# Prologue of a gated cross-attention kernel: four groups of work put in another order

## The chip, the cores and the metric

One core of one Trainium2 chip runs the kernel. Its engines are TensorE (PE; PEld is its weight load), VectorE (DVE), ScalarE (ACT), GpSimd (POOL) and SyncE (SP), which issues every DMA here. The metric is the device time of one execution, in microseconds.

## The reference, cut to what matters

```
x = x + tanh(g_xattn) * attention(layernorm(x), ctx, ctx)      # 16 heads of 32, 64 keys for each batch
x = x + tanh(g_ffn) * (round_and_clip(layernorm(x) / s) * s @ (ternary - 1).T + bias)
# attention: q = xn @ Wq + bq; k = ctx @ Wk + bk; v = ctx @ Wv + bv
#            softmax(q k / sqrt(32)) v @ Wo + bo
# x: 8 batches of 1024 rows of 512, f32; ctx: 8 x 64 x 256; act_scale s is a scalar
```

## The kernel before, in words

The 8192 rows are cut into 16 groups of 512 (four tiles of 128 rows), two groups for each batch. Every f32 operand of a product is split into a high and a low f16 half, and a product is three matmuls (high by high, high by low, low by high). Each engine has its own program, written out by hand, and runs it in order; semaphores tie the programs together. SP has one queue: a wait in it holds every DMA behind it.

Work on a group goes over several steps. In step s, group s has its scores, probabilities and values, group s + 1 its queries, group s + 2 its normalising and transposes, and group s - 1 its output projection and its second half, the feed-forward. `step` is the same on every engine for steps 1 to 14; ahead of it stands the prologue, which this change touches, with group 0 alone, the weights and the keys and values of all batches.

The prologue by engine:

- SP loads the first group, the context and the weights wk, wq, wv, the small vectors (the last is bias_b), then wt (the ternary weight) and wo, 1 MB each. `transpose_xn(g, slot)` then issues two transposing DMAs of the high and low halves of normalised x, one for tiles 0 and 1 and one for 2 and 3, each after POOL's low halves (semaphore xn_split). It loads x of group 2, places the keys of batch 0 in kb_hi (`move_keys`), and the queries of group 0 (`move_queries`: first the part q_hilo, later q_max, for chunk pairs n = 0 and 1, each after low_qT of DVE, semaphore qT_ready). The transposes of group 1 stand between n = 0 and n = 1. The values are collected (v_all) and placed, and step 0 loads res, transposes group 2 and places the queries of group 1.
- POOL builds the two selectors in kb_lo (affine_select; they pick the row maximum of a head in the second score matmul), subtracts the high half from normalised x (`low_xn`, for each tile), and clears q_max.
- ACT normalises tile by tile (`normalise`, `high_xn`). It may write tile t only after POOL's low half of tile t - 2, since xn has two buffers. After tile 3 of group 0 it makes wq_hi in four pieces, then the high halves of the keys, wv_hi, group 1, and between the tiles of group 1 the high halves of the queries (`high_qT`).
- DVE makes the low halves of the weights (`low_weight`), statistics (`stats1`), low halves of keys, values and queries (`low_kv`, `low_qT`), converts wt to bf16, takes the row maxima of the scores (`row_max`), spreads the transposed maxima into q_max (`spread_max`), and folds bv Wo into bo_b, which POOL adds to x.
- PE projects keys, the queries of group 0, values, transposes wt, projects group 1's queries in four chunks (`project_q`), computes the scores for the maxima (`score_for_max`), projects bv (`project_bv`), transposes the maxima, and computes the scores again with the maximum subtracted (`score`).

What ties the change to the rest: wt's conversion stands on DVE between low_qT(0,0) and low_qT(0,1):

```
low_qT(0, 0)
dve.wait_ge(wv_hi_ready, 1)
low_weight(wv_lo, wv32, wv_hi).then_inc(wv_ready, 1)
dve.wait_ge(wt_loaded, 16)
V.tensor_scalar(wtb, wt32, -1.0, None, ALU.add).then_inc(wtb_ready, 1)
low_qT(0, 1)
```

and the first score of a step waits for all its queries:

```
if t == 0 and has(s - 1):
    pe.wait_ge(q_placed, Q_MOVES * (s + 1))
```

Of the kernel before, what the change touches and what calls it, by code (L numbers as in the profile page):

```python
# [29 lines left out]
P = 128  # L30
# [5 lines left out]
T = GT // P  # L36
G = B * L // GT
GPB = L // GT
C = D // P
# [37 lines left out]
def build(nc, x, ctx_in, g_x, g_f, wq, bq, wk, bk, wv, bv, wo, bo, wt, bias, act_scale, out):  # L77
    x_g = x.rearrange("b (g p t) d -> (b g) p t d", g=GPB, p=P)
    out_g = out.rearrange("b (g p t) d -> (b g) p t d", g=GPB, p=P)

    with ExitStack() as ctx:
# [152 lines left out]
        def _(sp):  # L234
# [18 lines left out]
            sp.dma_start(wt32, wt.rearrange("(k p) n -> p k n", p=P)).then_inc(wt_loaded, 16)  # L253
            sp.dma_start(wo32, wo.rearrange("(k p) n -> p k n", p=P)).then_inc(wo_loaded, 16)
# [4 lines left out]
            def transpose_xn(g, slot):  # L259
                for n in range(2):  # L260
                    sp.wait_ge(xn_split, T * g + 2 * n + 2)
                    sp.sem_inc(split_seen, 1)
                    tiles = slice(2 * n, 2 * n + 2)
                    sp.dma_start(xnT[:, slot, tiles, :, :, :].rearrange("p t h c n -> p (t h c) n"),  # L264
                                 xn_hilo[:, tiles, :, :].rearrange("p t h d -> p (t h d)"),
                                 transpose=True).then_inc(xnT_ready, 16)
# [67 lines left out]
            transpose_xn(0, 0)  # L334
            sp.wait_ge(xn_ready, T)
# [6 lines left out]
            for n in range(2):  # L342
# [3 lines left out]
                if n == 0:  # L346
                    transpose_xn(1, 1)
                    sp.wait_ge(xn_ready, 2 * T)
                    sp.dma_start(x_in[:, 1, :, :], x_g[3]).then_inc(x_loaded[1], 16)
# [37 lines left out]
        def _(pe):  # L387
# [202 lines left out]
            project_q(1, 0, 1, 0)  # L590
# [4 lines left out]
            score_for_max(0, 0, 0, 1)  # L595
            score_for_max(0, 0, 0, 2)
            score_for_max(0, 0, 0, 3)
            pe.wait_ge(wt_ready, 2)
            project_bv()
            project_q(1, 0, 1, 1, range(0, C // 2))  # L600
            transpose_max(0)
            project_q(1, 0, 1, 1, range(C // 2, C))
# [234 lines left out]
        def _(dve):  # L837
# [211 lines left out]
            for t in range(T):  # L1049
                row_max(0, t)  # L1050
            dve.wait_ge(bv_projected, 1)
# [3 lines left out]
            for c in range(C):  # L1055
                spread_max(0, c)
            low_qT(1, 0)
            low_qT(1, 1)
# [66 lines left out]
        def _(pool):  # L1125
# [77 lines left out]
            gp.tensor_scalar(wk_hi, wk32, WSCALE, None, ALU.mult).then_inc(wk_hi_ready, 1)  # L1203
            for bank in range(2):
# [4 lines left out]
            for t in range(T):  # L1209
                low_xn(0, t)  # L1210
# [59 lines left out]
```

## Time and profile before

| what | value |
|---|---|
| median of 3 runs | 665.53 us (663.15 to 665.7) |
| profiled execution, its own time | 666.51 us |
| its span, first to last instruction | 664.7 us |
| mean granted clock of TensorE | 0.97 |
| PE busy | 588.5 us, 89% of the span |
| DVE, POOL, ACT busy | 500.9, 416.1, 399.0 us |
| DMA | 110.40 MB, mean 166 GB/s |

A granted clock of 1 is 2.4 GHz, 0.5 is 1.2 GHz. A busy share is a mean over the prologue, fourteen like steps and the end, which have different limits; so a stretch is read from its own rows. "Idle before" is the time an engine stood idle ahead of a row, with what ended it.

### The profile page before, as it was taken

To read this page: it belongs to the slowest core of one execution; us is meant where nothing else is said; L and a number is where in the kernel's file an instruction comes from. 1 tells how busy PE (TensorE), PEld (TensorE's weight loads), DVE (VectorE), ACT (ScalarE), POOL (GpSimd) and SP (SyncE) were. 2 spreads that over 40 slices of the span, in tenths; PEclk is the share of its full clock that TensorE was granted. 3 is DMA by queue.
4 is the path that set the end of the run, shared out by engine and by line. 5 is a ranking of instruction groups with operands and counts; after the bars stand their busy time and mean duration, and the time that the engine had idled before them with its cause. 6 is when DMAs were issued, how large, how long until landed. Compare 5 with 4: busy or idle time off the path is not lost.

```text
span 664.7 us, 12255 instructions
## 1 busy us (share of the span) xinstructions
PE 588.5 (89%) x4471; PEld 315.1 (47%) x4500; DVE 500.9 (75%) x1086; ACT 399.0 (60%) x614; POOL 416.1 (63%) x339
## 2 busy tenths in 40 slices
PE   2395899999999999999999999999999999999494
PEld 1143364545455554645454554546454545545251
DVE  4575677878878787878788787878787786768464
ACT  2665658474756668584747576685847475462740
POOL 7432456849394866768493948667684939183663
PEclk9797999999999999999999999999999999999797
DMA  8959874777758577767577577967676665443004
GB/s 294 232 129 212 171 205 100 220 132 182 206 128 249 117 223 146 244 106 216 138 184 204 129 223 152 232 127 243 108 215 139 185 145 127 136 114 141 17 17 158
DMA packets 170875, 110.40 MB, mean 166 GB/s; under 512 B 136000, under 2 KB 162112, under 8 KB 164928
## 3 DMA queue, kind: packets, MB, share of 16 engines
q1 hardware_dynamic: 170816, 109.62, 64.8%
q8 instruction: 36, 0.59, 0.4%
q14 instruction: 23, 0.19, 0.1%
HBM read 38.80 MB, written 16.78 MB: 84 GB/s over the span
## 4 chain that ended last, share of the span: by engine, by line
PE 34%; DVE 24%; ACT 21%; issue 10%; POOL 5%; SPq 3%; DMA 3%; DVEq 0%; POOLq 0%; ACTq 0%
PE ps_proj L391 21%; ACT pT_hi L694 8%; ACT p L692 7%; DVE res L923 4%; PE ps_score L423 4%; DVE res L887 3%; DVE pT_lo L864 3%; DVE nmax L881 3%; ACT qT_hi L675 3%; PE ps_tr L476 3%; POOL res L1161 2%; SPq L264 2%; PE ps_proj L500 2%; DVE qT_lo L876 2%; DVE a L908 2%
## 5 line engine op out<-in xcount | busy, mean ns | idle before, releaser
L391 PE MATMUL ps_proj<-xnT,wq_hi 128*128 128x512 f16 x512 | 153.5, 382 | 13.3 <-DMA xnT<-xn_hilo 13.0
L1150 POOL TENSOR_TENSOR pT_lo<-p,pT_hi 128x1024 f16<-128x1024 f32 x48 | 101.6, 2130 | 38.1 <-ACT pT_hi L694 38.0
L656 ACT ACTIVATE attT_hi<-ps_tr 128x512 f16<-128x512 f32 x64 | 38.0, 597 | 135.8 <-PE ps_tr L476 135.8
L1139 POOL TENSOR_TENSOR xn_hilo<-xn,xn_hilo 128x512 f16<-128x512 f32 x64 | 73.9, 1163 | 47.3 <-ACT xn_hilo L656 47.3
L391 PE MATMUL ps_proj<-wo_hi,attT_hi 128*128 128x512 f16 x256 | 97.2, 380 | 5.1 <-DVE attT_lo L939 5.1
L1135 POOL TENSOR_TENSOR rstd<-ve,half 128x2 f32<-128x2 f32 x32 | 22.5, 703 | 120.5 <-DVE ve L898 120.5
L391 PE MATMUL ps_proj<-xnT,wq_lo 128*128 128x512 f16 x256 | 97.5, 381 | 0.0
L391 PE MATMUL ps_proj<-wo_lo,attT_hi 128*128 128x512 f16 x256 | 97.0, 379 | 0.0
L391 PE MATMUL ps_proj<-wo_hi,attT_lo 128*128 128x512 f16 x256 | 97.0, 379 | 0.0
L1161 POOL TENSOR_TENSOR res<-res,bias_b 128x512 f32<-128x512 f32 x64 | 79.5, 1276 | 10.9 <-DVE pT_lo L864 10.9
L391 PEld LDWEIGHTS ps_proj<-xnT,wq_hi 128*128 128x128 f16 x512 | 48.8, 98 | 72.9 <-issue 14.8
L881 DVE TENSOR_REDUCE nmax<-ps_score 128x16 bf16<-128x1024 f32 x64 | 77.6, 1216 | 6.4 <-PE ps_score L423 6.4
L876 DVE SCALAR_TENSOR_TENSOR qT_lo<-ps_proj,bqk,qT_hi 128x512 f16<-128x512 f32 x64 | 47.7, 747 | 42.9 <-ACT qT_hi L675 42.9
L1157 POOL TENSOR_TENSOR res<-res,bo_b 128x512 f32<-128x512 f32 x64 | 79.5, 1276 | 0.0
L500 PE MATMUL ps_proj<-wt_T,yqT 128*128 128x512 bf16 x227 | 60.7, 389 | 16.7 <-DVE qT_lo L876 10.2
L699 ACT ACTIVATE y<-res,nmean 128x512 f32<-128x512 f32 x64 | 46.1, 721 | 40.2 <-DVE nmean L893 40.2
L692 ACT ACTIVATE p<-ps_score 128x1024 f32<-128x1024 f32 x64 | 66.6, 1041 | 3.1 <-PE ps_score L446 2.6
L887 DVE SCALAR_TENSOR_TENSOR res<-ps_proj,consts,res 128x512 f32<-128x512 f32 x64 | 47.9, 749 | 26.5 <-PE ps_proj L391 26.2
L710 ACT ACTIVATE ps_tr<-res,nb,a 128x512 f32<-128x512 f32 x64 | 50.9, 799 | 28.2 <-DVE nb L912 26.9
L694 ACT ACTIVATE pT_hi<-ps_score 128x1024 f16<-128x1024 f32 x64 | 66.9, 1046 | 0.0
L462 PE MATMUL ps_score<-vb_hi,pT_hi 128*128 128x66 f16 x512 | 55.0, 196 | 13.1 <-DVE pT_lo L864 12.8
L462 PEld LDWEIGHTS ps_score<-vb_hi,pT_hi 128*128 128x128 f16 x512 | 48.5, 98 | 25.6 <-issue 20.2
(99 smaller groups left out, 1234.1 us busy)
## 6 DMA issues: line engine op xcount, KB each, us to landing
res<-in_x SPq DMA_DIRECT2D x16, 1024.0 KB, 6.0
x_in<-in_x SPq DMA_DIRECT2D x15, 1024.0 KB, 6.9
out_x<-res SPq DMA_DIRECT2D x15, 1024.0 KB, 4.8
q_hilo<-qT_hi SPq DMA_DIRECT2D x64, 128.0 KB, 2.4
q_hilo<-qT_lo SPq DMA_DIRECT2D x64, 128.0 KB, 2.4
q_max<-qT_hi SPq DMA_DIRECT2D x64, 128.0 KB, 2.4
x_in<-in_x SPq DMA_DIRECT2D x2, 512.0 KB, 4.9
y<-in_L_xattn_Wq SPq DMA_DIRECT2D x1, 1024.0 KB, 7.9
```

The source lines that it names most:

```text
L391: last = pe.matmul(dst, lhsT, rhs, start=k0 and n == 0, stop=k1 and n == len(pairs) - 1)
L462: pe.matmul(dst, pT_hi[:, p, ts], vb_hi[bank][:, p, :], start=True, stop=False)
L500: last = pe.matmul(ps_proj[:, t % 2, :], yqT[:, t, k, :], wt_T[:, k, :], start=k == 0, stop=k == C - 1)
L692: nc.scalar.activation(p32[:, c % 2, :], ps_score[:, c % 2, :], ACT.Exp, scale=SM_SCALE, bias=PSCALE_LN).then_inc(p32_ready, 1)
L694: nc.scalar.activation(pT_hi[:, 2 * c:2 * c + 2, :].rearrange("p a n -> p (a n)"), ps_score[:, c % 2, :], ACT.Exp, scale=SM_SCALE, bias=PS ...
L876: V.scalar_tensor_tensor(out=qT_lo[:, c, :], in0=ps_proj[:, c % 2, :], scalar=bqk16[:, 0, c:c + 1], in1=qT_hi[:, c, :], op0=ALU.add, op1=A ...
L881: V.tensor_reduce(nmax[:, t, :], ps_score[:, t % 2, :].rearrange("p (h k) -> p h k", k=KEYS), AX_X, ALU.max, negate=True).then_inc(max_rea ...
L887: V.scalar_tensor_tensor(out=res[:, slot, t, :], in0=ps_proj[:, t % 2, :], scalar=consts[:, 0:1], in1=res[:, slot, t, :], op0=ALU.mult, op ...
L1139: gp.tensor_tensor(xn_hilo[:, t, 1, :], xn[:, t % 2, :], xn_hilo[:, t, 0, :], ALU.subtract).then_inc(xn_split, 1)
L1150: gp.tensor_tensor(pT_lo[:, 2 * c:2 * c + 2, :].rearrange("p a n -> p (a n)"), p32[:, c % 2, :], pT_hi[:, 2 * c:2 * c + 2, :].rearrange("p ...
L1157: gp.tensor_tensor(res[:, slot, t, :], res[:, slot, t, :], bo_b[:, :], ALU.add).then_inc(res_biased, 1)
L1161: gp.tensor_tensor(res[:, slot, t, :], res[:, slot, t, :], bias_b[:, :], ALU.add).then_inc(x1_biased, 1)
```

## The change

Four edits, all of them in the prologue. SP issues the loads of wt and wo behind the two transposes of group 0 instead of ahead of them. POOL makes the four low halves of group 0 ahead of the two selectors. SP issues the first transposing half of group 1 behind the queries n = 0, as before, but the queries n = 1 ahead of the second half and of the load of x for group 3. PE interleaves the scores for the maxima with the query chunks 0 and 1 of group 1 and transposes the maxima ahead of project_bv; DVE spreads the maxima and makes low_qT(1,0) and low_qT(1,1) ahead of the two steps that make bo_b.

```diff
--- before.py
+++ after.py
@@ -250,14 +250,12 @@
                              (bo_b[:, :], bo.rearrange("(a b) -> a b", a=1).partition_broadcast(P)),
                              (bias_b[:, :], bias.rearrange("(a b) -> a b", a=1).partition_broadcast(P))):
                 sp.dma_start(dst, src).then_inc(small_loaded, 16)
-            sp.dma_start(wt32, wt.rearrange("(k p) n -> p k n", p=P)).then_inc(wt_loaded, 16)
-            sp.dma_start(wo32, wo.rearrange("(k p) n -> p k n", p=P)).then_inc(wo_loaded, 16)
 
             for slot in range(2):
                 sp.sem_inc(out_stored[slot], 16)
 
-            def transpose_xn(g, slot):
-                for n in range(2):
+            def transpose_xn(g, slot, halves=(0, 1)):
+                for n in halves:
                     sp.wait_ge(xn_split, T * g + 2 * n + 2)
                     sp.sem_inc(split_seen, 1)
                     tiles = slice(2 * n, 2 * n + 2)
@@ -332,6 +330,8 @@
                     sp.dma_start(out_g[s - 1], res[:, 1 - slot, :, :]).then_inc(out_stored[1 - slot], 16)
 
             transpose_xn(0, 0)
+            sp.dma_start(wt32, wt.rearrange("(k p) n -> p k n", p=P)).then_inc(wt_loaded, 16)
+            sp.dma_start(wo32, wo.rearrange("(k p) n -> p k n", p=P)).then_inc(wo_loaded, 16)
             sp.wait_ge(xn_ready, T)
             sp.dma_start(x_in[:, 0, :, :], x_g[2]).then_inc(x_loaded[0], 16)
             sp.wait_ge(zeroed, 6)
@@ -343,10 +343,9 @@
                 sp.wait_ge(qT_ready, 2 * n + 2)
                 for part in QUERY_PARTS[0:2]:
                     move_queries(*part, n, q_first[0])
-                if n == 0:
-                    transpose_xn(1, 1)
-                    sp.wait_ge(xn_ready, 2 * T)
-                    sp.dma_start(x_in[:, 1, :, :], x_g[3]).then_inc(x_loaded[1], 16)
+                transpose_xn(1, 1, (n,))
+            sp.wait_ge(xn_ready, 2 * T)
+            sp.dma_start(x_in[:, 1, :, :], x_g[3]).then_inc(x_loaded[1], 16)
             move_keys(*key_parts(0)[2], 0, kb_first[1])
             for n in range(2):
                 move_queries(*QUERY_PARTS[2], n, q_first[1])
@@ -587,19 +586,18 @@
             transpose_wt(0)
             transpose_wt(1)
 
-            project_q(1, 0, 1, 0)
             pe.wait_ge(kv_split, C + B // 2)
             pe.wait_ge(kb_first[0], K_HI_MOVES)
             pe.wait_ge(q_first[0], Q_HILO_MOVES)
             score_for_max(0, 0, 0, 0)
             score_for_max(0, 0, 0, 1)
+            project_q(1, 0, 1, 0)
             score_for_max(0, 0, 0, 2)
             score_for_max(0, 0, 0, 3)
+            project_q(1, 0, 1, 1)
             pe.wait_ge(wt_ready, 2)
+            transpose_max(0)
             project_bv()
-            project_q(1, 0, 1, 1, range(0, C // 2))
-            transpose_max(0)
-            project_q(1, 0, 1, 1, range(C // 2, C))
             pe.wait_ge(q_first[1], Q_MOVES - Q_HILO_MOVES)
             pe.wait_ge(kb_first[1], K_MOVES - K_HI_MOVES)
             score(0, 0, 0)
@@ -1048,14 +1046,14 @@
             V.tensor_scalar(bias_b[:, :], bias_b[:, :], gate[:, 1:2], None, ALU.mult).then_inc(bias_ready, 1)
             for t in range(T):
                 row_max(0, t)
+            for c in range(C):
+                spread_max(0, c)
+            low_qT(1, 0)
+            low_qT(1, 1)
             dve.wait_ge(bv_projected, 1)
             link(V.scalar_tensor_tensor(out=bo_b[:, :], in0=ps_tr[:, 1, :], scalar=1.0 / WSCALE, in1=bo_b[:, :],
                                         op0=ALU.mult, op1=ALU.add))
             V.tensor_scalar(bo_b[:, :], bo_b[:, :], gate[:, 0:1], None, ALU.mult).then_inc(biases_ready, 1)
-            for c in range(C):
-                spread_max(0, c)
-            low_qT(1, 0)
-            low_qT(1, 1)
             for t in range(T):
                 stats1(2, 1, t)
             variance(3)
@@ -1201,13 +1199,13 @@
             rsqrt1(0, 0)
             pool.wait_ge(wk_loaded, 16)
             gp.tensor_scalar(wk_hi, wk32, WSCALE, None, ALU.mult).then_inc(wk_hi_ready, 1)
+            for t in range(T):
+                low_xn(0, t)
             for bank in range(2):
                 selector = kb_lo[bank].rearrange("p a (h k) -> p a h k", h=2)
                 gp.affine_select(out=selector, in_=selector, compare_op=ALU.not_equal, fill=SSCALE, base=-64,
                                  pattern=[[-2, PAIRS], [-1, 2], [0, KEYS]],
                                  channel_multiplier=1).then_inc(masks_ready, 1)
-            for t in range(T):
-                low_xn(0, t)
             gp.memset(q_max[:, :, :].rearrange("p a n -> p (a n)").bitcast(F32), 0.0).then_inc(zeroed, 1)
             rsqrt1(1, 1)
             for t in range(T):
```

## Rows read from the trace of the kernel before

**Rows 1.** Waits of PE, 130 to 600 us: us in total, times, longest.
```profile
PE ps_proj L500 <- DVE qT_lo L876: 9.4, 13, 0.7
```

**Rows 2.** Chain that ended last, first 120 us: start, us, what.
```profile
18.54 9.07 SPq L264
...
27.73 4.22 DMA xnT<-xn_hilo
...
32.09 4.17 PE ps_proj L391 x12
...
52.50 7.90 DMA q_hilo<-qT_lo
...
72.71 0.22 PE ps_score L445
...
74.44 2.59 PE ps_proj L391 x12
```

**Rows 3.** Line 1206, selectors: ns min/median/max, first and last start.
```profile
L1206 POOL TENSOR_SCALAR_AFFINE_SELECT kb_lo<-kb_lo x2: 1158/1688/2217, 12.9 to 15.0; 128x1024 f16<-128x1024 f16 x2
```

**Rows 4.** Timeline of POOL: start, us, what, idle before.
```profile
16.17 2.26 POOL L1139 TENSOR_TENSOR xn_hilo<-xn,xn_hilo 128x512 f16<-128x512 f32 x2
...
20.28 1.16 POOL L1139 TENSOR_TENSOR xn_hilo<-xn,xn_hilo 128x512 f16<-128x512 f32 x1 [0.21 <-ACT xn_hilo L656]
```

**Rows 5.** Timeline of SP's queue: start, us of issue, what.
```profile
9.00 0.43 SPq L252 DMA_DIRECT2D bias_b<-in_L_ffn_bias  x1
...
11.60 0.51 SPq L254 DMA_DIRECT2D att<-in_L_xattn_Wo  x1
18.54 11.08 SPq L264 DMA_TRANSPOSE xnT<-xn_hilo  x2
...
30.79 5.28 SPq L300 DMA_DIRECT2D kb_hi<-kT_hi  x8
41.67 1.34 SPq L287 DMA_DIRECT2D q_hilo<-qT_hi  x2
...
44.93 4.51 SPq L264 DMA_TRANSPOSE xnT<-xn_hilo  x2
...
70.26 8.48 SPq L264 DMA_TRANSPOSE xnT<-xn_hilo  x2
...
86.53 1.27 SPq L287 DMA_DIRECT2D q_max<-qT_hi  x2
```

**Rows 6.** DMA issues of the whole run: count, size, median us to landing.
```profile
q_max<-qT_hi SPq DMA_DIRECT2D x64, 128.0 KB, 2.4
...
att<-in_L_xattn_Wo SPq DMA_DIRECT2D x1, 1024.0 KB, 16.1
...
bias_b<-in_L_ffn_bias SPq DMA_DIRECT2D x1, 256.0 KB, 13.5
```

**Rows 7.** Timeline of ACT.
```profile
28.67 0.82 ACT L664 ACTIVATE xn<-x_in,nb,rstd 128x512 f32<-128x512 f32 x1 [3.14 <-DVE nb L871]
...
63.26 0.69 ACT L675 ACTIVATE qT_hi<-ps_proj,bqk 128x512 f16<-128x512 f32 x1 [5.52 <-DMA q_max<-qT_hi]
```

**Rows 8.** Timeline of DVE.
```profile
37.00 0.75 DVE L876 SCALAR_TENSOR_TENSOR qT_lo<-ps_proj,bqk,qT_hi 128x512 f16<-128x512 f32 x1 [6.39 <-ACT qT_hi L675]
...
38.80 2.18 DVE L1026 TENSOR_SCALAR yqT<-pT_hi 128x2048 bf16<-128x2048 int32 x1
...
69.73 0.69 DVE L1052 SCALAR_TENSOR_TENSOR bo_b<-ps_tr,bo_b 128x512 f32<-128x512 f32 x1 [3.43 <-PE ps_tr L391]
...
81.90 1.24 DVE L864 TENSOR_TENSOR pT_lo<-p,pT_hi 128x1024 f16<-128x1024 f32 x1 [1.39 <-ACT pT_hi L694]
```

**Rows 9.** Waits of SP, first 90 us: us in total, times, longest.
```profile
SPq L278 <- DVE qT_lo L876: 1.1, 1, 1.1
```

**Rows 10.** Timeline of PE, 80 to 100 us.
```profile
91.33 0.61 PE L423 MATMUL ps_score<-kb_hi,q_hilo 128*128 128x128 f16 x8 [0.33 <-issue]
```

**Rows 11.** Busy time by stretch; PEclk is the granted clock.
```profile
core 0: us, PE busy (x) PEld busy (x) DVE busy (x) ACT busy (x) POOL busy (x), PEclk, DMA share, GB/s
...
24.00:25.00 1.00, 0.00 (x0) 0.00 (x0) 1.00 (x3) 1.00 (x3) 0.00 (x0) 0.86 0.66 256
```

## Prediction

> **What bounds the kernel now.** I read the waits of PE first, then the chain that ended last over the first 120 us, then the timelines of POOL, SP, DVE and ACT under that chain. In the steady state PE waits for DVE alone: the largest of four such waits is 9.4 us in 13 steps, all four are on DVE, and none is on a transfer [rows 1]. A step there repeats, so what the prologue gains or loses is carried to the end as it is. The prologue is another matter: the reader is to see in its chain one instruction of SP, the issue of the first transpose, lasting 9.07 us, then 4.22 us until the second half has landed, and only then PE's first projection at 32.09; later 7.90 us go to the landing of the last q_hilo move [rows 2].
>
> I call "shift" the time by which a point comes earlier than before.
>
> **Selectors behind the low halves.** The two selectors start at 12.9 and last 1.158 and 2.217 us [rows 3]; the first two low halves follow from 16.17, and the first transpose is issued at 18.54 [rows 4, 5]. Put ahead, the low halves start at 12.9 and end 2.26 later: the first transpose can be issued at 15.2, and the fourth low half (done at 21.44) ends at 18.1, ACT's normalising being held by POOL. Shift 3.3. The selectors then run from 18.1, beside wq_lo on DVE, and their only other reader, the key moves, comes at 28. So their price is what they do to wq_lo: nothing, or two selectors at 1.158 us, 2.3 us. wq_lo itself can start 3.3 earlier, its inputs coming from ACT behind the fourth high half. Nearest row: the selector that ran beside DVE's wk_lo was the one that took 2.217, 1.06 more than the other. I take 1.0 for DVE, so wq_lo and the second group's statistics shift by 2.3, with 1.0 and 3.3 as ends.
>
> The Trainium skill (SBUF — State Buffer, Who interferes with whom) says that a VectorE instruction with two inputs in SBUF, as wq_lo has, contends with a GpSimd one that reads SBUF, and that one of the two then waits for the whole of the other. By that rule wq_lo would pay up to the 2.3 and the sum below would be 6.9 in place of 8.2; without it 9.2. The stretched selector agrees with such a contention, which speaks against this part of the change.
>
> **Weight loads behind the first transposes.** wo is issued at 11.60 and lands 16.1 later, at 27.7 [rows 5, 6]. The first transpose's issue ends at 18.54 + 9.07 = 27.61: the same moment. Where a 1 MB load stands right ahead (from 70.26) two transposes take 8.48 us to issue, where none does (44.93) they take 4.51 [rows 5]. So I read the 9.07 as the transpose held behind the weights. With both weights gone, what is ahead is the small loads: the last, bias_b, is issued at 9.00 and lands 13.5 later, at 22.5. Early bound: nothing holds, the second half is issued at 18.1 and lands 4.22 later, at 22.4. Late bound: held to 22.5, landing at 26.8. I take the middle, 24.5, for PE's first projection (before 32.09).
>
> The Trainium skill (DMA: Bandwidth & Descriptors, rules for kernel authors) says a transpose next to ordinary DMAs needs nothing; that is about correctness, and if it were also so for time, the 9.07 would be the transpose's own and the second rival below would hold, at 660.8. The trace disagrees, with 4.51 against 8.48.
>
> **What is late next: ACT and DVE.** ACT reaches the second group's first normalising at 28.67, held by DVE [rows 7]; with the shift of 2.3 that is 26.4. Four ACT steps of the two first tiles (an estimate from 0.82 for that row and the same for the others with their overlap: 2.8) bring it to 29.2, qT_hi adds 0.75: low_qT(0,0) starts at 29.95 instead of 37.00 [rows 8], and PE, done with its first column by 24.5 + 2.6 = 27.1, doesn't hold it. Behind it on DVE stand the low half of wv, the conversion of wt (38.80, 2.18 us) and low_qT(0,1), after which SP goes on at 41.67: from 37.00 that is 4.67. So SP's first query moves come at 34.6, shift 7.0. Ends: 8.0 if the selectors cost nothing; 5.3 with the late transpose (26.8 + 4.17 for twelve matmuls at half clock + 0.7 = 31.7 for low_qT(0,0)).
>
> The moved loads keep a cover: wt must land before DVE wants it, at 31.8, and it is issued at 20 to 25. In front of the key moves there are now wt, wo and the third x load; the moves issue in 5.28 us [rows 5], from 28.4 (keys' low halves, shift 2.3) to 33.7, still ahead of 34.6. If the loads come later than 31.8, each us costs one us in low_qT(0,1), which stands behind wt's conversion.
>
> **Queries between halves.** Once its first query moves are issued, SP waits in the prologue for landings, which shift with its own issues, and 1.1 us for DVE's qT_lo in place_queries [rows 9]. The work between is the same in another order, so SP keeps its shift of 7.0. The last query moves now stand behind one transpose half instead of two and a 1 MB load: issued at about 42.5, landed at 45.5 (before 60.4, 7.90 after issue). So maxima can start 15 us early.
>
> **Maxima between the q chunks, bo_b later.** PE's order becomes scores 0 and 1, q chunk 0, scores 2 and 3, q chunk 1. The chunk waits for the second group's second half, at 48; all of this is done by 54.1. Next comes ACT's high_qT(1,0), held until the q_max moves land: 63.26 [rows 7], shift 7.0, so 56.3. The maxima, transposed in time, then spread at once, where before they were behind bo_b on DVE (69.73, after 3.43 us idle [rows 8]). With 0.7 for high_qT and 1.2 (an estimate from such ACT and DVE rows) for the spread's first part, score(0,0,0) moves from 72.7 [rows 2] to 58.2: shift 14.5. bo_b's two steps (0.69 and an estimate of as much again) move between low_qT(1,1) and the next statistics; cover is DVE's 1.39 us idle before the last low probabilities at 81.90 [rows 8]. Cost nothing; without the cover 1.4.
>
> **Where the 14.5 stops.** Step 1's first score waits for all queries of step 1. Before, SP's last q_max move is issued by 86.53 + 1.27 = 87.8, lands some 1.8 later (2.4 after its start, 0.6 of it issue), and PE arrives at 91.33, later than that [rows 5, 6, 10]. Now PE arrives at 76.8, but SP, with its 7.0 and the 1.1 us wait gone, ends at 79.7, landing 81.5. SP in step 0 has the values, the res load and the 8.48 us of transposes behind it, and can't go faster. Shift that passes into the steady state: 91.33 - 81.5 = 9.8. PE stands empty about 5 us there, as it did ahead of 24 to 25 us, where the granted clock fell [rows 11]; twelve matmuls after such a gap took 4.17 instead of 2.59 [rows 2], so I charge 1.6. **Sum:** 9.8 - 1.6 = 8.2 us. The profiled execution took 666.51 us (span 664.7), so 658.3; it is 1.0 above the median shown (665.53), hence **657.3**. Its own range: 10.8 with neither selector price nor clock price (654.7), 5.5 with late transposes and weights one us late (660.0).
>
> **Rivals.**
> 1. SP is not what stops it: place_queries finds its transposes free sooner and the whole 14.5 arrives: 651. For it: nothing in the rows but the 15 us of the scores; against: 8.48 with a load ahead. Chance 0.08.
> 2. The change doesn't free the transpose: its 9.07 is its own, as the first of the run. Then it is issued from 15.2 to 24.3, the second half lands 4.22 after 24.4 at 28.6, and at half clock low_qT(0,0) starts at 28.6 + 4.17 + 0.7 = 33.5: shift 3.5 in place of 7.0, and 8.2 becomes 4.7: 660.8. For it: it is the first transpose of the run. Against it: 27.61 beside 27.7. Chance 0.07.
> 3. The other side: wt late. It is now issued near 23; if it took the 16.1 of wo again it would land at 39, about where DVE converted it before (38.80), and SP's shift is gone: with the 1.1 and the 1.6, about 666, no change. From there each us of wt is one us of the end, so slower by over 0.5% (3.3 us, about what a measurement of this kernel can tell from no change) begins at a landing near 42, 19 us from issue, longer than the longest in the trace, wo's 16.1. For it: three loads of 1 MB in a row behind two transposes, where one transpose already took 9.07 with loads ahead; against it: nothing but the small loads then stands ahead of them. Chance 0.10 for 662 and above, 0.04 of it slower.
>
> My forecast has 0.75. Faster: 0.75, 0.08 and 0.07, less 0.05 for several prices at their bad ends, 0.85; same 0.06 + 0.05 = 0.11; slower 0.04. The range runs from 652 to 662.5: it leaves out rival 1 and most of rival 3, under 2 in 10.
>
> **What would show it.** The first transpose issued near 15.2, its issue ending by 22.5, PE's projection at 22.4 to 26.8; query moves at 34.6; first scores near 45.5; q_max landing near 56; a gap of PE of about 5 us before the first score of step 1 with q_hilo or q_max as releaser and a lower granted clock behind it; after it equal steps. The prediction is wrong if the transpose's issue still takes 9 us, if DVE waits for wt, or if that gap isn't there.

## The result, and the profile after

The changed kernel took 661.95 us (median of 7 executions, 660.05 to 663.71), the kernel before 665.99 beside it: ratio 0.9935, interval 0.9921 to 0.9948, a gain of 4.0 us by the medians. Faster, as forecast, but with half of the 8.2 that the forecast gave, and 4.7 us above its 657.3. The profiled execution took 660.05 (span 658.3), where the forecast for it was 658.3; it is the lowest of its seven. So the miss has two parts: 1.75 us that the profile can explain, and the larger one, 2.9 us, between the profiled execution and the median: the median lies 1.9 above that execution, where the forecast had put it 1.0 below.

The lines of SP's queue that answer to [rows 5] (start, us of issue, what):

```profile
15.95 5.79 SPq L262 DMA_TRANSPOSE xnT<-xn_hilo  x2
...
30.03 5.26 SPq L298 DMA_DIRECT2D kb_hi<-kT_hi  x8
36.18 1.34 SPq L285 DMA_DIRECT2D q_hilo<-qT_hi  x2
...
64.28 7.62 SPq L262 DMA_TRANSPOSE xnT<-xn_hilo  x2
...
80.38 1.27 SPq L285 DMA_DIRECT2D q_max<-qT_hi  x2
```

The first transposes no longer stand 11.08 us in SP's queue but 5.79, and the first query moves come 5.5 us earlier (41.67 before). The group that stands behind step 0's 1 MB load still takes 7.62.

POOL, answering to [rows 3, 4]; its first row is wk_hi, under the buffer's name attT_lo, which the change doesn't touch:

```profile
9.68 2.78 POOL L1201 TENSOR_SCALAR attT_lo<-pT_lo 128x1024 f16<-128x1024 f32 x1
12.54 3.31 POOL L1137 TENSOR_TENSOR xn_hilo<-xn,xn_hilo 128x512 f16<-128x512 f32 x2
...
17.69 1.16 POOL L1137 TENSOR_TENSOR xn_hilo<-xn,xn_hilo 128x512 f16<-128x512 f32 x1 [0.21 <-ACT xn_hilo L654]
18.80 3.18 POOL L1206 TENSOR_SCALAR_AFFINE_SELECT kb_lo<-kb_lo 128x1024 f16<-128x1024 f16 x2
```

DVE, answering to [rows 8], with wq_lo and the second group's statistics (st):

```profile
12.50 1.22 DVE L995 SCALAR_TENSOR_TENSOR attT_lo<-pT_lo,attT_lo 128x1024 f16<-128x1024 f32 x1 [0.31 <-POOL attT_lo L1201]
...
18.16 4.95 DVE L995 SCALAR_TENSOR_TENSOR wq_lo<-y,wq_hi 128x512 f16<-128x512 f32 x4 [3.40 <-ACT wq_hi L654]
23.04 2.46 DVE L858 BATCH_NORM_STATS2 st<-x_in 128x6 f32<-128x512 f32 x4
...
31.51 0.75 DVE L874 SCALAR_TENSOR_TENSOR qT_lo<-ps_proj,bqk,qT_hi 128x512 f16<-128x512 f32 x1 [1.57 <-ACT qT_hi L673]
```

wk_hi, wq_lo and the statistics in the kernel before:

```profile
10.01 2.78 POOL L1203 TENSOR_SCALAR attT_lo<-pT_lo 128x1024 f16<-128x1024 f32 x1
...
20.75 3.04 DVE L997 SCALAR_TENSOR_TENSOR wq_lo<-y,wq_hi 128x512 f16<-128x512 f32 x4 [5.64 <-ACT wq_hi L656]
...
23.71 2.46 DVE L860 BATCH_NORM_STATS2 st<-x_in 128x6 f32<-128x512 f32 x4
```

The reader is to see two stretched groups. The first pair of low halves, which now runs beside wk_lo (here under the buffer's name attT_lo, at 12.50), takes 3.31 us where it took 2.26; wq_lo, which now runs beside the selectors, takes 4.95 where it took 3.04. And 0.33 us of the earlier starts on POOL and DVE stood there ahead of the change's first step, since wk_hi starts at 9.68 and not at 10.01; over all the profiles it starts between these two, whichever parts of the change are in (10.01 with the selectors ahead, below).

ACT, answering to [rows 7]:

```profile
28.00 0.81 ACT L662 ACTIVATE xn<-x_in,nb,rstd 128x512 f32<-128x512 f32 x1 [4.89 <-DVE nb L869]
...
56.43 0.69 ACT L673 ACTIVATE qT_hi<-ps_proj,bqk 128x512 f16<-128x512 f32 x1 [2.32 <-DMA q_max<-qT_hi]
```

The chain that ended last, answering to [rows 2, 10]:

```profile
44.98 4.36 DMA xnT<-xn_hilo
...
49.48 4.24 PE ps_proj L390 x12
...
54.62 2.59 PE ps_proj L390 x12
...
57.53 2.70 PE ps_tr L390 x12
60.22 0.22 PE ps_score L444
...
75.75 2.76 PE ps_proj L390 x12
78.52 5.05 issue
83.56 1.01 PE ps_score L422 x8
```

Before, PE came to step 1 at 91.33 and had all queries there; now it comes at 78.52 and stands empty for 5.05 us, until the queries that SP issued up to 80.38 + 1.27 = 81.65 have landed. (The profile puts the gap down to "issue", not to a transfer; that it is the queries follows from the program, which waits for q_placed there, and from the run with the load of res moved, below.) Behind that gap its clock is at the lower level, as the stretches show (PEclk is the granted clock, here 0.50, that is 1.2 GHz; the gap at 49 us has the same):

```profile
49.00:51.00 2.00, 1.52 (x4) 0.58 (x5) 2.00 (x2) 1.60 (x3) 0.93 (x1) 0.53 0.74 254
...
84.00:86.00 2.00, 2.00 (x18) 1.94 (x16) 1.22 (x1) 0.53 (x1) 0.00 (x0) 0.50 1.01 426
```

The steady state is the same. Stores of out_x, one for each step, in the kernel before and then in the changed one (count, ns, first and last start):

```profile
L332 SPq DMA_DIRECT2D out_x<-res x14: 358/360/369, 126.0 to 600.8; - x14
```

```profile
L330 SPq DMA_DIRECT2D out_x<-res x14: 357/358/365, 119.7 to 594.3; - x14
```

Thirteen steps lie between the first store and the last: 474.8 us before, 474.6 after. The first store comes 6.3 us earlier, and that, with 0.2 us of steps, is the 6.46 us by which the profiled execution is shorter (666.51 - 660.05). So all of the gain was made in the prologue and carried to the end as it was.

### The profile page after: what moved, and what is told of

Its sections match the earlier page's. It is cut to its first block, busy times and chain, and to the rows that moved or that the text cites. A ratio compares the mean times of both kernels' runs of the same rounds, so it can differ in the third digit from the quotient of the medians.

```text
span 658.3 us, 12285 instructions
## 1 busy us (share of the span) xinstructions
PE 592.5 (90%) x4500; PEld 315.2 (48%) x4500; DVE 500.1 (76%) x1086; ACT 398.2 (60%) x614; POOL 417.3 (63%) x339
## 4 chain that ended last, share of the span: by engine, by line
PE 34%; DVE 25%; ACT 22%; issue 11%; POOL 5%; DMA 1%; SPq 1%; DVEq 0%; POOLq 0%; ACTq 0%
PE ps_proj L390 21%; ACT pT_hi L692 8%; ACT p L690 7%; DVE res L921 4%; PE ps_score L422 4%; DVE res L885 3%; DVE pT_lo L862 3%; PE ps_tr L475 3%; ACT qT_hi L673 3%; POOL res L1159 2%; DVE nmax L879 2%; PE ps_proj L499 2%; DVE qT_lo L874 2%; DVE a L906 2%; ACT y L697 2%
## 5 line engine op out<-in xcount | busy, mean ns | idle before, releaser
L1137 POOL TENSOR_TENSOR xn_hilo<-xn,xn_hilo 128x512 f16<-128x512 f32 x64 | 75.4, 1188 | 50.0 <-ACT xn_hilo L654 49.9
L499 PE MATMUL ps_proj<-wt_T,yqT 128*128 128x512 bf16 x256 | 67.2, 389 | 12.5 <-DVE qT_lo L874 6.9
```

Source lines behind the costliest of these rows:

```text
L499: last = pe.matmul(ps_proj[:, t % 2, :], yqT[:, t, k, :], wt_T[:, k, :], start=k == 0, stop=k == C - 1)
L1137: gp.tensor_tensor(xn_hilo[:, t, 1, :], xn[:, t % 2, :], xn_hilo[:, t, 0, :], ALU.subtract).then_inc(xn_split, 1)
```

## The experiments

Each kernel is told by its difference from the changed one, where nothing else is said. For each I read where step 1's first score starts, since the span less that start hardly moves: 573.4 in the kernel before (664.7 - 91.3), 574.7 in the changed one (658.3 - 83.6). The difference, 1.3, goes with the lowered clock behind the gap: the four profiles whose granted clock is at 0.50 behind that gap have 574.7 to 575.2, the ten where it stays at 1.00 have 572.6 to 573.9, by the means 1.7 apart. The clock can also fall ahead of step 1, where PE takes up the probabilities times the values (apply_v) after a wait of 2 to 3 us: where it falls there, in six profiles, PE needs 8.4 to 8.6 us from there to the end of its work ahead of step 1's first score, and 7.6 where it doesn't, as in the kernel before and in the changed one.

**The changed kernel unaltered, and with the selectors ahead of the low halves.** The second edit:

```diff
-            for t in range(T):
-                low_xn(0, t)
             for bank in range(2):
                 ...
                                  channel_multiplier=1).then_inc(masks_ready, 1)
+            for t in range(T):
+                low_xn(0, t)
```

> The changed kernel once more, unaltered, for a second profile and more times: its seven times lay from 660.05 to 663.71 us while those of the kernel before lay closer together, and the profiled one was the fastest. Theory: the prologue always makes the same waits, and what differs between executions is where TensorE's granted clock falls and rises around its two gaps (ahead of group 1's first query chunk, and ahead of the first score of step 1), at most 2 us; median again 662, ratio 0.994. Rival: landings of transfers differ, then the gap ahead of step 1's first score itself differs by 2 us or more from the 5.0 us of the first profile.

Measured: 659.96 (657.69 to 661.52), ratio 0.9906, interval 0.9888 to 0.9924, span 658.4. The second profile has the same waits, but PE comes to step 1 at 79.55, 1.0 later, and waits 3.69 instead of 5.05; the first score starts at 83.24, 0.3 earlier. The stretch at the lower clock that lies at 24 to 28 us in the first profile lies at 32 to 37 here. So the rival of that run, a gap that differs by 2 us, didn't come. The same kernel thus has medians 2 us apart in two sets of 7 and 6 executions. The ratios' intervals only just meet, at 0.992, which is a gain of about 5 us; what is below 2 us between two medians I read from the profiles.

> The changed kernel with the two selectors ahead of the low halves again, as before the change. Theory: the selectors beside wq_lo on VectorE cost most of what the earlier low halves brought there (wq_lo 4.95 us in the changed kernel, 3.04 before), so undoing this part loses little: low halves from 16.2, wq_lo from 20.7 in 3.0 us, statistics 0.6 us later than in the changed kernel, SyncE's first query moves at 36.8 in place of 36.2, end 0.6 us later, 662.6. Rival: the part is worth the 3.3 us by which the low halves come earlier, since it frees the first transpose: end 665.

Measured: 662.32 (660.54 to 663.58), ratio 0.9947, interval 0.993 to 0.9963. DVE in this kernel:

```profile
20.75 3.04 DVE L995 SCALAR_TENSOR_TENSOR wq_lo<-y,wq_hi 128x512 f16<-128x512 f32 x4 [5.64 <-ACT wq_hi L654]
23.71 2.46 DVE L858 BATCH_NORM_STATS2 st<-x_in 128x6 f32<-128x512 f32 x4
```

This is the control for the selectors' step. With them ahead, the statistics start at 23.71; with them behind, at 23.04. That part moved the statistics by 0.67 us at most, where the prediction had 2.3: wq_lo starts 2.6 earlier, and 1.9 of it is lost by its own 4.95 in place of 3.04. POOL's wk_hi starts at 10.01 here, as before the change, so 0.33 of the 0.67 isn't the part's. At the end the part's worth stays open: the spans are 0.4 to 0.5 apart, the median is 2.4 above that of the unaltered kernel beside it and 0.4 above that of the first set, and the transposes behind the load of res happened to take 9.33 us to issue here.

**Selectors last, with the clearing of q_max beside wq_lo in their place.**

```diff
             for t in range(T):
                 low_xn(0, t)
+            gp.memset(q_max[:, :, :].rearrange("p a n -> p (a n)").bitcast(F32), 0.0).then_inc(zeroed, 1)
             for bank in range(2):
                 ...
-            gp.memset(q_max[:, :, :].rearrange("p a n -> p (a n)").bitcast(F32), 0.0).then_inc(zeroed, 1)
             rsqrt1(1, 1)
```

> The changed kernel with the clearing of q_max ahead of the two selectors on GpSimd, so that the selectors run behind most of wq_lo. Theory: wq_lo takes 3.0 to 3.4 us in place of 4.95, the second group's statistics come 1.6 to 1.9 us earlier, so do SyncE's query moves (34.5) and the last q_max move (80.0), and the end: 660.2. Rival: the end is set by something else than this path (TensorE's clock, landings): 662, no difference from the changed kernel.

Measured: 659.39 (657.88 to 660.68), ratio 0.9899, interval 0.988 to 0.9917; span 656.1, 2.3 below the unaltered kernel's. POOL and then DVE:

```profile
18.89 1.80 POOL L1204 MEMSET q_max<- 128x2048 f32 x1
20.65 2.80 POOL L1207 TENSOR_SCALAR_AFFINE_SELECT kb_lo<-kb_lo 128x1024 f16<-128x1024 f16 x2
```

```profile
18.27 3.04 DVE L995 SCALAR_TENSOR_TENSOR wq_lo<-y,wq_hi 128x512 f16<-128x512 f32 x4 [3.40 <-ACT wq_hi L654]
21.22 2.46 DVE L858 BATCH_NORM_STATS2 st<-x_in 128x6 f32<-128x512 f32 x4
```

With the memset beside it wq_lo takes 3.04 us again, and the statistics start 1.8 us earlier, at 21.22. So the selectors, not POOL's being busy, stretched wq_lo. What wq_lo gains is passed on: SP's first query moves come at 34.36 (forecast for the change 34.6), and step 1's first score at 80.87 (forecast 81.5). The medians are only 0.6 apart, less than what they can tell. The Trainium skill (SBUF — State Buffer, Who interferes with whom) sets a VectorE instruction with two SBUF inputs against a GpSimd one that reads SBUF, not against one that only writes it; both rows agree, 4.95 beside the selectors and 3.04 beside the memset.

**Step 0's load of res ahead of the prologue's moves.** SP issues it behind the load of x for group 2 and not in step 0, right ahead of the transposes.

```diff
-                if has(s):
+                if has(s) and not (isinstance(s, int) and s == 0):
                 ...
             sp.dma_start(x_in[:, 0, :, :], x_g[2]).then_inc(x_loaded[0], 16)
+            sp.wait_ge(out_stored[0], 16)
+            sp.dma_start(res[:, 0, :, :], x_g[0]).then_inc(res_loaded[0], 16)
```

> The changed kernel with step 0's res load (1 MB) issued right behind the x load of group 2, in SyncE's idle time near 24 us, in place of right ahead of step 0's transposes. Theory: what stops the prologue's gain is SyncE's own work in step 0; without the load ahead the two transposes issue in 4.5 to 5 us in place of 7.6 and start 0.7 earlier, place_queries starts near 68.3, its second half near 73, the last q_max move lands near 79, TensorE's gap ahead of step 1's first score falls from 5.0 to 1 us and the clock stays up: 656.5. Rival: that gap has another cause (keys, or the scores' own inputs): it stays at 5 us, end 662.

Measured: 656.85 (656.2 to 658.03), ratio 0.9864, interval 0.9847 to 0.9881, span 654.4. SP's queue:

```profile
64.23 6.05 SPq L262 DMA_TRANSPOSE xnT<-xn_hilo  x2
...
77.42 1.26 SPq L285 DMA_DIRECT2D q_max<-qT_hi  x2
```

PE's wait ahead of step 1's first score (us in total, times, longest):

```profile
PE ps_score L424 <- issue: 0.3, 1, 0.3
```

The transposes take 6.05 us to issue in place of 7.62, the last query moves are issued 3.0 us earlier, PE's gap ahead of step 1 falls from 5.05 to 0.3, and the clock stays up behind it. PE itself comes 2.7 us later, at 81.2; 1.0 of that is the clock, which falls at apply_v here. So SP's queue did set the end of the prologue, and the load ahead of the transposes was part of its length. The expected time held, and so did the mechanism; that PE would come later was not expected, and hides part of what SP gained.

**Without the maxima part.** PE's and DVE's order of the scores for the maxima, project_bv, the query chunks and bo_b is put back to that of the kernel before.

```diff
+            project_q(1, 0, 1, 0)
             ...
             score_for_max(0, 0, 0, 1)
-            project_q(1, 0, 1, 0)
             score_for_max(0, 0, 0, 2)
             score_for_max(0, 0, 0, 3)
-            project_q(1, 0, 1, 1)
             pe.wait_ge(wt_ready, 2)
-            transpose_max(0)
             project_bv()
+            project_q(1, 0, 1, 1, range(0, C // 2))
+            transpose_max(0)
+            project_q(1, 0, 1, 1, range(C // 2, C))
             ...
```

> The changed kernel with TensorE's and VectorE's part undone: query chunk 0 ahead of the scores for the maxima, project_bv ahead of chunk 1 and the maxima's transpose, bo_b ahead of spread_max, as before the change. Theory: that part only brings TensorE earlier to a place where it waits for SyncE's queries of step 1. Undone, the first score after the maxima comes some 4 us later, TensorE's gap ahead of step 1's first score falls from 4 to 5 us to 0 to 1, the lowered clock behind it goes away, and the end stays where it is for the changed kernel or 1 us ahead of it: 660 (ratio to before 0.990 to 0.994). Rival: the part is worth its 4 us at the end too: 664.

Measured: 659.34 (659.01 to 662.94), ratio 0.9908, interval 0.9888 to 0.9927, span 657.2. PE's wait ahead of step 1's first score:

```profile
PE ps_score L422 <- issue: 0.8, 1, 0.8
```

PE comes to step 1 at 83.5, 5 us later (0.9 of it by the clock at apply_v), and waits 0.84 there instead of 5.05; the first score starts at 84.34. The part that moved PE most gains nothing at the end: what it saves, PE waits for SP, and without the wait the lowered clock behind it is not paid either.

**Only the weight loads moved**, everything else as before the change.

```diff
-            sp.dma_start(wt32, wt.rearrange("(k p) n -> p k n", p=P)).then_inc(wt_loaded, 16)
-            sp.dma_start(wo32, wo.rearrange("(k p) n -> p k n", p=P)).then_inc(wo_loaded, 16)
 ...
             transpose_xn(0, 0)
+            sp.dma_start(wt32, wt.rearrange("(k p) n -> p k n", p=P)).then_inc(wt_loaded, 16)
+            sp.dma_start(wo32, wo.rearrange("(k p) n -> p k n", p=P)).then_inc(wo_loaded, 16)
```

> The kernel before with one part of the change: the loads of wt and wo behind the two transposes of group 0. Theory: this part carries most of the gain. The transpose is still issued at 18.5, but its issue is not held to 27.6; the second half lands near 26, the projection takes 4.2 us at half clock, the first low half of the queries is then set by the second group's normalising, 32.2 in place of 37.0, and SyncE and TensorE both come 4.8 us earlier from there on: 661.1. Rival: the first transpose's 9 us are its own: lands at 32 as before, 665.9.

Measured: 660.39 (659.6 to 661.11), ratio 0.9914, interval 0.9901 to 0.9927, span 658.5. SP's queue:

```profile
18.29 5.03 SPq L262 DMA_TRANSPOSE xnT<-xn_hilo  x2
...
36.61 1.34 SPq L285 DMA_DIRECT2D q_hilo<-qT_hi  x2
```

The two transposes of [rows 5] take 5.03 us in place of 11.08, from nearly the same start. This part alone gives all that the four give together (spans 658.5 and 658.3). That settles the second rival, that the 9.07 us were the first transpose's own: they were the weight loads ahead of it.

**The transposes of group 2 ahead of the values.** The load of res stays in step 0.

```diff
             sp.sem_inc(q_placed, Q_MOVES)
+            transpose_xn(2, 0)
             sp.wait_ge(v_moved, 64)
 ...
-                if has(s + 2):
+                if has(s + 2) and not (isinstance(s, int) and s == 0):
                     transpose_xn(s + 2, slot)
```

> The changed kernel with the two transposes of group 2 issued ahead of SyncE's wait for the values (v_moved), in place of behind the placing of the values and the res load. Theory: SyncE's step 0 stops the gain; now the transposes issue from 57 to about 62 while SyncE would wait, the queries of step 1 follow the values and the res load near 66, their second half waits for VectorE's low_qT near 71.3 and the last lands at 77, ahead of TensorE's arrival at 78.5. The gap ahead of step 1's first score is gone, the clock stays up: 653.5. Rival: the values, placed later, hold TensorE at apply_v instead, and the gain is under 2 us: 658 or more.

Measured: 660.17 (659.35 to 661.22), ratio 0.9907, interval 0.9893 to 0.9922, span 659.4. My expectation missed. SP's queue, and then a wait of PE in the first 92 us (us in total, times, longest):

```profile
57.60 7.82 SPq L262 DMA_TRANSPOSE xnT<-xn_hilo  x2
65.47 1.28 SPq L304 DMA_DIRECT2D vb_hi<-v_all  x2
...
68.15 0.62 SPq L314 DMA_DIRECT2D res<-in_x  x1
...
76.36 1.26 SPq L285 DMA_DIRECT2D q_max<-qT_hi  x2
```

```profile
PE ps_score L462 <- DMA vb_lo<-v_all: 3.1, 1, 3.1
```

Two things ate what the queue had won (its last query moves are issued 4 us earlier). The transposes hold the values, which PE now waits 3.1 us for; as it waits 2.1 for DVE at the same place in the changed kernel, that costs 1.0. And the load of res stands right ahead of the query moves, which land late behind it. DMA issues from 60 to 90 us (KB each, median us to landing), where the same four take 3.0 in the changed kernel:

```profile
q_max<-qT_hi SPq DMA_DIRECT2D x4, 128.0 KB, 6.1
```

The load itself has landed by 75.4, ahead of the last moves' issue, so that these are late through what has piled up in the queue behind it is argued; the next run takes the load away. Step 1's first score starts at 84.49 with a gap of 5.3 us ahead of it, later than in the changed kernel.

**All three of these together** (selectors last, res early, transposes early).

> The changed kernel with three further moves: selectors behind the clearing of q_max, the res load of step 0 behind the x load of group 2, and the transposes of group 2 ahead of the wait for the values. Theory: with SyncE out of the way in step 0 the end follows TensorE's arrival at step 1, which comes 1.9 us earlier with wq_lo back at 3.0 us: 651.5, and the times of the executions lie closer together than the 3.7 us of the changed kernel. Rival: wq_lo doesn't matter once SyncE doesn't stop it: as the kernel with the transposes alone moved, 653.5.

Measured: 653.35 (652.71 to 654.26), ratio 0.9809, interval 0.9792 to 0.9825, span 651.0, 1.9 above what I expected. With the res load gone from between them, the query moves land in time (q_max in 2.7 us) and the early transposes pay. PE waits 2.15 us for the values, which is only 0.1 more than it waits there for DVE in the changed kernel.

**As the last, with only the first transposing half ahead of the values.**

```diff
             sp.sem_inc(q_placed, Q_MOVES)
-            transpose_xn(2, 0)
+            transpose_xn(2, 0, (0,))
             sp.wait_ge(v_moved, 64)
             place_values(0, 0)
+            transpose_xn(2, 0, (1,))
             step(0, 0, 0, 0)
```

> The kernel with all three moves, but of group 2's transposes only the first half is issued ahead of the wait for the values; the second goes behind their placing. Theory: in the kernel with all three moves apply_v waited 2.2 us for the last placed value; with only one half ahead the values are placed 3 us earlier, that wait goes, the second half still comes in time, and TensorE reaches step 1's first score 1.5 to 2 us earlier: 651.5. Rival: apply_v then waits for VectorE's last low probabilities, as in the kernel before, and the gain is under 0.5 us: 653.3.

Measured: 652.57 (651.89 to 654.32), ratio 0.9801, interval 0.9784 to 0.9818, span 650.3. SP's queue:

```profile
55.23 4.30 SPq L262 DMA_TRANSPOSE xnT<-xn_hilo  x1
...
62.58 3.04 SPq L262 DMA_TRANSPOSE xnT<-xn_hilo  x1
...
72.74 1.26 SPq L285 DMA_DIRECT2D q_max<-qT_hi  x2
```

PE at apply_v:

```profile
69.20 0.19 PE L465 MATMUL ps_score<-vb_hi,pT_hi 128*128 128x66 f16 x1 [2.06 <-DVE pT_lo L866]
```

The last query moves are issued 7.6 us earlier than in the changed kernel, and step 1's first score starts at 76.9, 0.6 earlier than in the last kernel. The values are no longer what PE waits for, but it waits 2.06 us for DVE's low probabilities in their place, as the rival said, and starts there at 69.20 where the last kernel started at 68.81. What brings the first score forward is the clock: it falls at apply_v in the last kernel (8.6 us to the end of PE's work ahead of step 1) and not here (7.6). So holding half of the transposes back shows no gain of its own, and the 0.8 us between the medians is less than they can tell. This is the fastest version by its median: 2% below the kernel before.

**What the change's other parts are worth there.** Three kernels take something from this fastest version: the first has the change's weights part alone beside the two moves on SP (selectors, queries and maxima as before the change); the second lacks only the maxima part; the third has the selectors where the change put them. Their edits are those shown above.

> The kernel before with the weight loads behind the first transposes, the res load of step 0 early and group 2's transposes half ahead of, half behind the values; the selectors, the query order and the maxima as before the change. Theory: the change's other parts gain nothing while SyncE's step 0 stops TensorE, but are worth TensorE's earlier arrival once it doesn't. Here TensorE arrives as late as in the kernel with the weights alone (83.8 us), so only that kernel's gap of 1.2 us is gained: 659.2, some 7 us behind the kernel with all parts. Rival: the other parts are worth nothing in any case: 652 to 653.

> The version with the two transfers moved on SP and the selectors last, but with the order of the maxima, the value-bias projection and the second group's queries of the kernel before. Theory (with SP out of the way, the maxima between the q chunks decide when PE reaches step 1): PE arrives as late after the first query moves as in the run without the maxima part (83.5 with moves at 36.2), that is near 81.8 with moves at 34.5; no gap before step 1's first score; end 573.5 later, 655.3 of span, 657 us. Rival (the maxima part is worth nothing here either): step 1's first score near 76.8, span 650.3, 652.6 us.

> The same version, but with the selectors where the change put them, beside wq_lo. Theory (the selectors stretch wq_lo, and what that loses passes to the end once SP holds nothing): wq_lo takes 4.95 us in place of 3.04, the first query moves come near 36.2 in place of 34.5, step 1's first score near 78.4, 654.2 us. Rival (their place costs nothing): 652.6 us.

| kernel | median, us (range) | ratio (interval) | span | first query moves | step 1's first score |
|---|---|---|---|---|---|
| fastest version | 652.57 (651.89 to 654.32) | 0.9801 (0.9784 to 0.9818) | 650.3 | 34.52 | 76.9 |
| selectors as in the change | 655.47 (654.16 to 656.44) | 0.9833 (0.9813 to 0.9854) | 653.7 | 36.40 | 80.6 |
| without the maxima part | 655.77 (654.31 to 657.23) | 0.9843 (0.9822 to 0.9863) | 655.3 | 34.39 | 81.5 |
| weights part and SP's moves alone | 659.82 (659.02 to 660.33) | 0.9899 (0.9885 to 0.9912) | 657.2 | 36.77 | 84.6 |

The three other parts, worth nothing beside the weights while SP set the end, are together worth 6.9 us of span here (7.3 by the medians). Without the maxima part PE comes 4.5 us later. By the medians the part is worth 3.2 once SP holds nothing; by the spans 5.0, of which 0.8 is the clock's, which falls at apply_v there and not in the fastest version. The selectors' place is worth 1.9 at the query moves and 3.4 in the span (2.9 by the medians). Their wq_lo is the one of the changed kernel again:

```profile
18.37 4.96 DVE L999 SCALAR_TENSOR_TENSOR wq_lo<-y,wq_hi 128x512 f16<-128x512 f32 x4 [3.40 <-ACT wq_hi L658]
```

That is 1.5 more than wq_lo's stretch. PE's first projection of group 1 takes 5.21 us there at 49.84, against 4.44 at 47.57 in the fastest version, and the granted clock is at 0.50 from 48 to 54 us there and back at 1.00 by 52 in the fastest version; and PE waits 0.74 ahead of step 1, against 0.12. Nothing separates these from the spread of executions, so the 1.5 stays open.

## Why the prediction was off, step by step

**Right: the weights.** The first transposes' issue, 11.08 us before, takes 5.79; PE's first projection starts at 23.98, between the two bounds and near the 24.5 taken. The conversion of wt waited for nothing, so the third rival (wt late) did not come.

**Wrong in size, and the main term of what the profile explains: the selectors' price.** The step that failed reads "I take 1.0 for DVE, so wq_lo and the second group's statistics shift by 2.3". It measured two things in its place. wq_lo lost 1.9 us to the selectors (4.95 against 3.04), not 1.0. And the start of wq_lo came 2.6 earlier, not 3.3, because the first pair of low halves took over the selector's old place beside wk_lo, and its stretch: 3.31 us, 1.05 more than 2.26, nearly the 1.06 that the selector had lost there [rows 3]. I had read this price from the selector's row and then charged the low halves nothing for standing in its place. So the statistics shift by 0.67, 0.33 of which wk_hi had already; without that it is 0.34 (3.3 - 1.05 - 1.9 gives 0.35). Both lie outside the ends of 1.0 and 3.3 that I gave, since the low halves' stretch was in neither; of the price of wq_lo alone, between nothing and 2.3, I took 1.0 and it was 1.9. That the selectors are the cause is shown by the run with the clearing of q_max in their place. The rule on two SBUF inputs, which the prediction weighed (the Trainium skill, SBUF — State Buffer, Who interferes with whom), gave a sum of 6.9; the profiled executions differ by 6.46. That sum too left out the low halves' stretch, so its nearness is in part luck.

**What followed from it.** ACT's normalising came at 28.00 (forecast 26.4), low_qT(0,0) at 31.51 (29.95), SP's first query moves at 36.18 (34.6), PE at step 1 at 78.52 (76.8), its first score at 83.56 (81.5). Each is 1.6 to 2.1 late. From the normalising to SP's moves, and by SP's queue to the first score, that is one lateness passed on; PE's own arrival at step 1 is late for other reasons as well (below), which cost nothing while it waits for SP. The shift that reached step 1 is 91.33 - 83.56 = 7.8 in place of 9.8. Of the shift of 5.5 at SP's first moves only 0.67 came with the statistics: the rest is the wait of low_qT(0,0) for the late transposes, 6.39 us before [rows 8] and 1.57 now. The weights alone, with the statistics at 23.46, have the same moves at 36.61, 0.4 later.

**Right by luck, on another path: queries and maxima.** ACT's high_qT(1,0) came at 56.43 (forecast 56.3), but SP didn't keep a shift of 7.0: its q_max moves start 5.2 earlier (55.96 before, 50.76 now). That they are in place 3.1 us after the end of their issue, before 4.7, made up the rest. Nor does score(0,0,0) follow high_qT: it starts at 60.06 (forecast 58.2) behind PE's own work, which runs without a wait from 49.48. That work starts 1.5 late (forecast 48), as SP does. Its first twelve matmuls took 4.24, with the granted clock at 0.53 there, 1.65 more than the twelve of the next chunk; the prediction charged the clock only ahead of step 1. So the second chunk was done at 57.21 (forecast 54.1). And project_bv's matmuls, which the prediction left out between the maxima's transposes and the score, took 2.70. That is why PE came to step 1 at 78.52 and not at 76.8.

**Right: SP stops it.** PE arrived 12.8 us earlier and 5.05 of that went in a gap (forecast: about 5). The first rival, that the whole shift arrives, needed SP out of the way; three experiments that took work from SP's queue ahead of step 1 gave 656.85, 653.35 and 652.57, and in the last of them the maxima part, worth nothing in the changed kernel, is worth 3 to 4 us. The clock's price was 1.3 between the two profiles and 1.7 by the means of all (forecast 1.6).

**The sum.** 7.8 - 1.3 = 6.5, against 8.2 forecast and 6.46 measured between the profiled executions. It closes because the 1.3 was read as what is left of the span; with the 1.7 it is 6.1.

**Wrong, and the larger part of the miss: from the profiled execution to the median.** The step reads "it is 1.0 above the median shown (665.53), hence" 657.3. It took the place of one profiled execution beside three times of the kernel before to be that of the changed kernel's too. Measured: the profiled execution of the changed kernel is 1.9 below its median, and that of before 0.5 above the median of seven. The second set of the same kernel has a median of 659.96, below this profiled execution, and a gain of 5.9 on the kernel before beside it. The cause of this spread stays open. In both sets the short executions go with a high mean granted clock: in the first, 660.05 to 661.23 us at 0.978 and 661.95 to 663.71 at 0.973 to 0.976; in the second, 657.69 at 0.986, 659.27 at 0.978 and 659.66 to 661.52 at 0.975 and 0.976. Which of the two brings the other isn't shown. The transposes of group 2 behind the 1 MB load change too, 7.46 to 9.33 us in seven profiled executions with that order on SP, and each such us is on the way to step 1 while SP sets it; but the two of the changed kernel itself took 7.46 and 7.62, so that this makes its spread is argued, not shown.

## What to carry to other kernels

A step that is moved takes over the neighbours of the place it moves to: price it beside them, from the row of whatever stood there before, as the selector's 2.217 us gave the low half's stretch to within 0.01. When several parts of a change all bring one point forward, look for the queue that joins them: here one part out of four gave all the gain until SP's transposes were taken from behind a 1 MB load, and then the part that had gained nothing was worth 3 to 4 us. In this kernel a 1 MB load cost nothing that the runs show where no query move stood right behind it in its queue; right ahead of such moves it went with landings 3 us later, and what the earlier transposes had gained was lost. And a median is not forecast from the place of one execution: two sets of the same kernel differ by 2 us.

## What the runs showed of the hardware that I had not expected

- The issue of a transposing DMA stretches with what was issued ahead of it, for loads of other buffers too: two of them took 11.08 us behind the weights and 5.03 without; 7.82 in a row right behind the moves of the queries and values; 6.05 where the res load had been issued 40 us earlier, and 7.62 right behind it.
- Short moves land late behind a 1 MB load in the same queue: q_max took 6.1 us (median of 4) with the res load right ahead of the query moves, 3.0 in the changed kernel, where 7.62 us of transposes lie between, and 2.7 with the load taken away.
- On POOL and DVE one instruction's stretch was close to a whole instruction of the other: the pair of low halves beside wk_lo lost 1.05 us, where wk_lo takes 1.22 and itself lost nothing: wv_lo, of the same shape, takes 1.22 too.
- The clock doesn't fall behind every like gap. The same wait of 2.06 us ahead of apply_v was followed by a granted clock of 0.50 in three profiles and by 1.00 in eight, and PE's work from there to step 1 took 8.4 to 8.6 us against 7.6.
